# Residual rows written to the HBM result array ahead of the scatters, scatters that add, and two shared products ahead of the blocks

### What does this kernel compute?

```python
# x: layer-normed rows (x3 in the kernel), N tokens of 128
vals, idx = top_k(logits, 2); gv = softmax(vals)
gates = zeros((N, 10)).at[arange(N)[:, None], idx].set(gv)
h  = elu(einsum('nd,edh->enh', x, e_w1) + e_b1[:, None, :])      # hidden 512
eo = einsum('enh,ehd->end', h, e_w2) + e_b2[:, None, :]
y  = einsum('end,ne->nd', eo, gates)
sh = conv1d(silu(conv1d(x, sh_w1)), sh_w2) + sh_b2               # shared expert
z  = x + y + sh                                                  # x is the residual
out = h_in + layernorm(z) * ln_g + ln_b
```

### What was edited?

The residual rows `x3` are stored by SyncE's queue into the first N rows of `ys_rows` once the rows are ready (only the other N rows are filled with zeros), and every scatter adds to what stands in `ys_rows` in place of overwriting it. The fetched sum then holds the residual already, so one VectorE addition after the blocks (tiles 4 to 6) and one TensorE product with the identity ahead of the blocks (tiles 0 to 3) are gone. For tiles 0 to 3, two of the shared expert's four down products now stand ahead of the last block: chunk 0 ahead of the blocks, where the residual product was, and chunk 1 at step 3, where chunk 0 was; chunks 2 and 3 follow the last block.

```diff
--- before.py
+++ after.py
@@ -395,10 +395,12 @@
             sp.wait_ge(S("pool_cst"), 4)
             xs_fill = xs_dram.rearrange("(j p) d -> p j d", p=P)
             sp.dma_start(xs_fill[:, :, 0:D], zero_s[:].rearrange("p (o d) -> p o d", o=1).broadcast_to([P, NB, D])).then_inc(S("xs_zero"), 16)
-            ys_fill = ys_dram[0:TOP * N, :].rearrange("(j p) d -> p j d", p=P)
-            sp.dma_start(ys_fill, zero_s[:].rearrange("p (o d) -> p o d", o=1).broadcast_to([P, TOP * NT, D])).then_inc(S("ys_zero"), 16)
+            ys_fill = ys_dram[N:TOP * N, :].rearrange("(j p) d -> p j d", p=P)
+            sp.dma_start(ys_fill, zero_s[:].rearrange("p (o d) -> p o d", o=1).broadcast_to([P, NT, D])).then_inc(S("ys_zero"), 16)
             sp.wait_ge(S("ld_spare"), 16)
             sp.dma_start(xs_fill[:, :, D:XW], spare_id[:]).then_inc(S("xs_zero"), 16)
+            sp.wait_ge(S("x3T_mm"), len(LN_GROUPS))
+            sp.dma_start(ys_dram[0:N, :].rearrange("(p i) d -> p i d", i=NT), x3).then_inc(S("ys_x3"), 16)
 
             def load_weights(j):
 
@@ -524,9 +526,10 @@
                 pool.wait_ge(S("xid_done"), k + 1)
                 if k == 0:
                     pool.wait_ge(S("ys_zero"), 16)
+                    pool.wait_ge(S("ys_x3"), 16)
                 for j in range(a, min(b, NB - 1)):
                     pool.wait_ge(S("yb_done"), j + 1)
-                    pool.indirect_dma_start(ys_dram, bass.IndirectOffsetOnAxis(ap=xid[:, j:j + 1], axis=0), yb[:, j % NY, :], None)\
+                    pool.indirect_dma_start(ys_dram, bass.IndirectOffsetOnAxis(ap=xid[:, j:j + 1], axis=0), yb[:, j % NY, :], None, compute_op=ALU.add)\
                         .then_inc(S(f"ys_out{j % NY}"), 16)
             for done, k in enumerate((1, 0)):
                 pool.wait_ge(S("var_done"), 3 * len(GROUPS) + done + 1)
@@ -903,11 +906,11 @@
                 lo, hi = HALVES[hf]
                 mm(ps[Z_BANKS[hf]][:, 0:hi - lo], gatesT, b2sh_s[:, lo:hi], start=False, stop=False)
 
-            def shared_down(hf, c, opens=False):
+            def shared_down(hf, c):
 
                 pe.wait_ge(S("tsh_done"), c + 1)
                 for i in TILES[hf]:
-                    mm(z_ps[i], tsh[:, c, i * P:(i + 1) * P], wsh2_s[:, c, :], start=(opens and i == TILES[hf][0]), stop=False)
+                    mm(z_ps[i], tsh[:, c, i * P:(i + 1) * P], wsh2_s[:, c, :], start=(c == 0 and i == TILES[hf][0]), stop=False)
 
             def last_block(hf):
 
@@ -920,10 +923,10 @@
             pe.wait_ge(S("y1_done"), HC - 1)
             pe.wait_ge(S("ld_sh2"), 16)
             pe.wait_ge(S("ld_b2"), 16)
-            residual(Z_BANKS[0], x3, TILES[0])
+            shared_down(0, 0)
             block_x(0)
             block_x(1)
-            shared_down(1, 0, True)
+            shared_down(1, 0)
             block_up(0)
             for step in range(2, NB + 3):
                 if step < NB:
@@ -931,14 +934,14 @@
                 if step <= NB:
                     block_up(step - 1)
                 if step == 3:
-                    shared_down(0, 0)
+                    shared_down(0, 1)
                 if step == NB + 2:
                     second_bias(0)
                 if step >= 3:
                     block_down(step - 3)
             second_bias(1)
             for hf in (1, 0):
-                for c in range(1, HC):
+                for c in range((2, 1)[hf], HC):
                     shared_down(hf, c)
                 pe.wait_ge(S("hot_done"), 1)
                 pe.wait_ge(S("y_last"), 2)
@@ -1478,9 +1481,8 @@
             V.scalar_tensor_tensor(y_last[:, 1], yb[:, (NB - 1) % NY, :], 1.0, y_last[:, 0], ALU.mult, ALU.subtract).then_inc(S("y_last"), 1)
             sl = TILE_RANGE[1]
             dve.wait_ge(S("z_mm"), 1)
-            link(V.tensor_tensor(zt[:, sl, :], tiles3(ps[Z_BANKS[1]], len(TILES[1])), x3[:, sl, :], ALU.add))
             dve.wait_ge(S("yg_sp1"), 16)
-            link(V.tensor_tensor(zt[:, sl, :], zt[:, sl, :], yg[:, 0, sl, :], ALU.add))
+            link(V.tensor_tensor(zt[:, sl, :], tiles3(ps[Z_BANKS[1]], len(TILES[1])), yg[:, 0, sl, :], ALU.add))
             dve.wait_ge(S("yg_act1"), 16)
             link(V.tensor_tensor(zt[:, sl, :], zt[:, sl, :], yg[:, 1, sl, :], ALU.add))
             ln_stats(3, zt_t, 1)
```

### Where does the old version spend its time?

One profiled execution on the slowest core, in us unless ns is written; L12 is line 12 of the kernel. 1 busy time (PEld: TensorE's weight loads), 2 busy tenths in 40 slices (PEclk: granted clock), 3 DMA queues, 4 the chain that ended last, 5 costly groups with the idle time before them and its releaser, 6 DMA issues.

```text
span 155.2 us, 3246 instructions
## 1 busy us (share of the span) xinstructions
PE 145.1 (94%) x1091; PEld 132.1 (85%) x1091; DVE 121.4 (78%) x356; ACT 77.3 (50%) x206; POOL 85.6 (55%) x84
## 2 busy tenths in 40 slices
PE   7998898999999879999999999999999999999950
PEld 2797697999999638989999979999999999979830
DVE  0088989988965789999486567999999999895771
ACT  2224960215504989980412326677777777741030
POOL 3073799799999984006777600254544455560230
PEclk9999999999999999999999999999999999999995
DMA  4999999995970004502992149999899994104303
GB/s 158 286 396 412 295 214 270 209 124 102 184 127 2 0 0 101 106 0 33 340 347 90 54 120 320 405 361 346 293 326 309 319 314 162 38 34 136 121 0 118
DMA packets 19764, 29.37 MB, mean 189 GB/s; under 512 B 4854, under 2 KB 14198, under 8 KB 19748
## 3 DMA queue, kind: packets, MB, share of 16 engines
q1 hardware_dynamic: 16984, 21.69, 44.6%
q0 software_dynamic: 1840, 6.31, 17.5%
q10 hardware_dynamic: 924, 1.17, 2.5%
HBM read 19.94 MB, written 5.28 MB: 163 GB/s over the span
## 4 chain that ended last, share of the span: by engine, by line
PE 69%; DVE 13%; ACT 7%; POOL 7%; issue 2%; DVEq 0%; POOLq 0%
PE psum L760 17%; PE psum L788 13%; PE psum L802 12%; PE psum L910 4%; PE psum L578 4%; POOL wu_l L495 3%; PE psum L544 3%; PE psum L649 2%; DVE prod L355 2%; PE psum L775 2%; DVE es L1275 2%; DVE pv L364 1%; POOL rstd L444 1%; PE psum L843 1%; ACT x L977 1%
## 5 line engine op out<-in xcount | busy, mean ns | idle before, releaser
L529 POOL DMA_INDIRECT ys_rows<-yb,xid x22 | 21.1, 961 | 25.2 <-ACT yb L1175 25.2
L1165 ACT ACTIVATE wu<-psum,wring 128x128 f32<-128x128 f32 x92 | 26.0, 371 | 11.3 <-PE psum L788 11.3
L1462 DVE SCALAR_TENSOR_TENSOR tb<-psum,wring,wu 128x128 f32<-128x128 f32 x92 | 25.9, 344 | 0.8
L802 PE MATMUL psum<-wring,tb 128*128 128x128 f32 x184 | 24.6, 276 | 0.2 <-DVE tb L1462 0.2
L788 PE MATMUL psum<-xTb,wring 128*128 128x128 f32 x184 | 24.3, 275 | 0.1
L802 PEld LDWEIGHTS psum<-wring,tb 128*128 128x128 f32 x184 | 22.4, 192 | 1.1 <-DVE tb L1462 1.0
L788 PEld LDWEIGHTS psum<-xTb,wring 128*128 128x128 f32 x184 | 22.4, 192 | 0.3 <-issue 0.3
L519 POOL DMA_INDIRECT xs_rows<-xT_s,slot x14 | 13.8, 989 | 14.6 <-DVE slot L1395 10.6
L364 POOL TENSOR_TENSOR pv<-es,vt 128x896 f32<-128x896 f32 (+3 forms) x5 | 16.5, 3410 | 1.2 <-DVE es L1275 1.2
L760 PE MATMUL psum<-dsf_h,wu_h 128*128 128x384 f32 (+1 forms) x48 | 11.6, 352 | 0.0
L666 PE MATMUL psum<-ident_s,pv 128*128 128x128 f32 x98 | 11.3, 272 | 0.0
(11 more groups left out here) (186 smaller groups left out, 285.5 us busy)
## 6 DMA issues: line engine op xcount, KB each, us to landing
wring<-wexp SPq DMA_DIRECT2D x23, 514.0 KB, 4.8
wu<-raw POOLq DMA_DIRECT2D x2, 1536.0 KB, 11.7
raw<-wsh SPq DMA_DIRECT2D x2, 768.0 KB, 9.2
xs_rows<-zero_s SPq DMA_DIRECT2D x1, 1472.0 KB, 15.9
ys_rows<-zero_s SPq DMA_DIRECT2D x1, 896.0 KB, 17.6
xT_s<-xT SPq DMA_DIRECT2D x2, 384.0 KB, 5.5
wu<-wsh SPq DMA_DIRECT2D x1, 768.0 KB, 7.7
wu<-wu_h POOLq DMA_DIRECT2D x1, 768.0 KB, 5.7
```

The source lines that it names most:

```text
L529: pool.indirect_dma_start(ys_dram, bass.IndirectOffsetOnAxis(ap=xid[:, j:j + 1], axis=0), yb[:, j % NY, :], None)\
L802: ins = mm(y_ps(j), tb[:, j % NTT, c, :], wring[:, j % NR, W2 + c * P:W2 + (c + 1) * P], start=(c == 0), stop=(c == HC - 1))
L1165: ins = A(eb[:, j % NEB, c, :], ps[U_BANKS[j % NU]][:, c * P:(c + 1) * P], ACT.Exp, bias=wring[:, j % NR, B1 + c:B1 + c + 1])
L1462: ins = V.scalar_tensor_tensor(tb[:, j % NTT, c, :], ps[U_BANKS[j % NU]][:, c * P:(c + 1) * P], wring[:, j % NR, B1 + c:B1 + c + 1], eb[:, ...
```

### How long did it take before?

| what | us |
|---|---|
| three timed runs | 157.49, 157.82, 158.56 (median 157.82) |
| profiled execution, its own time | 157.07 |
| its span | 155.2 |
| TensorE busy | 145.1 (94%) |
| VectorE busy | 121.4 (78%) |
| GpSimd busy | 85.6 (55%) |
| ScalarE busy | 77.3 (50%) |
| start of one scatter to the start of the next, steady part | 1.90 (131.69 to 133.59) |
| first product of block 0 / end of the last block's products | 93.56 / 139.63 |

### What happened to the run time?

The edit cost 3.2% of the run time.

The changed kernel takes 162.18 us (median of six runs, 161.73 to 163.41) against 157.76 us (157.45 to 158.56): ratio 1.0315, 95% interval 1.0276 to 1.0353. The ratio is not the quotient of the two medians, which is 1.028. The profiled execution has a span of 160.0 us against 155.2.

The account below looks back on a forecast made before the run. TensorE was taken to set the end, after the last block. Its 0.9 us gain was eaten by 1.1 us for the adding scatter's read, 0.2 us more in all: likeliest 158.0 us, range 156.9 to 160.8.

Parts of the forecast that it names:

- what the adding costs at the last landing: After the last block: each scatter also reads HBM rows, delaying the last landing and the end by 1.1 us (0.5 to 2).
- TensorE's 0.9 us: After the last block: one chunk's four products, 8 of 24 records at 0.11 us each, leave TensorE's chain, saving 0.9 us.
- a VectorE addition (0.56 us) less brings nothing: After the blocks: the removed addition was done before the fetched rows came; the next one waited 0.50 us for them.
- the work ahead of the blocks evens out: Ahead of the blocks: four 128-column products replace one of 512 columns, so no time is gained or lost.
- a late fetch move the end by its lateness alone: After the last block: no slack is left, so what the read adds to the last landing goes straight to the end.
- Scatters among the blocks: Among blocks: scatters land in 4.6 us, 2.6 more bearable; over 7.2, outputs wait, about 161 us; slower by over 1%: 0.28.

### Why was the prediction wrong?

Forecast was 158.0 us (156.9 to 160.8), no change most likely; measured were 162.18 us against 157.76 (ratio 1.0315, interval 1.0276 to 1.0353). The direction of each part was seen, the size of one term was not.

**Main cause.** A scatter that adds keeps GpSimd busy for 1.55 us, one that overwrites for 0.96. One can follow another every 1.85 us. The last blocks end 1.8 and 1.3 us apart, so GpSimd falls behind, the last scatter is issued late and lands late, and all after the blocks waits for it. With the scatters overwriting and everything else of the change kept, the ratio to the kernel before was 0.9985 (0.9946 to 1.0025); with the adding alone put into the kernel before it was 1.0277 (1.0205 to 1.035). With all but the last four adding it was 0.9997 (0.9958 to 1.0036), with only the last four adding 1.037 (1.0292 to 1.0449): the last four scatters are enough for the loss, and without them there is none. With only the very last one overwriting it was 1.0292 (1.0212 to 1.0373): that scatter still started late, behind an adding one, and two copies among the blocks waited for scatters to land.

**The step that failed: what the adding costs at the last landing.** The prediction put it at 1.1 us (0.5 to 2) and counted only the read of the HBM rows. Measured, the fetches came 2.32 us later behind the last copy, ScalarE's copy of the last block's result into its buffer (3.46 against 1.14 us). This is made up of: the last scatter starting 1.32 us behind the end of its copy in place of 0.27 (1.05 more); its instruction taking 1.85 us in place of 0.96 (0.89 more, of which 0.59 are those of every adding scatter and 0.30 come to the last one alone); and the landing behind the instruction's end, 1.71 us in place of 1.32 (0.39 more). Of 2.3 us, 1.9 lie in or ahead of GpSimd's instruction, and 0.4 behind its end. That is how the trace divides them; whether GpSimd computes or waits within the longer instruction, it doesn't show. With only the last four adding, nothing was behind before them, and the last scatter still started 1.04 us after its copy: the backlog is made in the last steps. The prediction never asked whether the instruction itself gets longer, and never set its period against the block's: the 22 waits of GpSimd for a copy, 25.2 us in all before, were the slack, and the change used up most of it (four such waits, 8.3 us, were left, 7.2 of them ahead of the first scatter).

**TensorE's 0.9 us: right in size, and worth nothing here.** One chunk's products gone from the end was to give 0.9 us. With overwriting scatters the stage from the issue of the fetches to VectorE's statistics of tiles 0 to 3 took 6.59 us in place of 7.48. With the adding ones TensorE waited 3.44 us at that place, so the work taken away only lengthened the wait. It can even have cost time: with adding alone, where that work stayed, TensorE waited 2.39 us, its clock stayed at 1.00 and the stage took 7.51 us; the changed kernel waited 3.44 us, fell to 0.55 and took 9.54. These are two single executions, and the whole times don't tell the kernels apart (1.0277 and 1.0315). That a VectorE addition (0.56 us) less brings nothing was right too: the one left waited 5.05 us for the fetched rows. That the work ahead of the blocks evens out was right: the first product of block 0 started at 93.59 us in place of 93.56, and the first copy of a result at 98.72 in place of 98.68.

**Behind the fetch: not forecast.** The prediction let a late fetch move the end by its lateness alone. It cost more. The second fetches landed 5.5 us after issue in place of 4.0, and TensorE came out of its 3.44 us of waiting with a granted clock of 0.55, so that its last products took 3.61 us in place of 1.93. Filler products in that wait held the clock at 1.00 and the products at 1.98 us. Together these outweighed the 0.9 us, and the stage grew from 7.48 to 9.54 us.

**Scatters among the blocks: the right danger, the limit a little too wide.** The prediction allowed a landing of 7.2 us before a copy has to wait for its buffer, counted from a scatter that starts with its copy's end. But it starts later: one copy ended at 110.59 us, its scatter started at 111.48 and landed 6.80 us on, at 118.28, and the buffer was wanted at 117.9. That cost 0.5 us here, and up to 1.6 us in other executions with adding scatters (42.62 us from first to last copy against 41.0). With all but the last four adding, it was 0.4 us in the trace and could not be told in the time.

**Open.** Why the second fetches were slow. They took 4.0 to 4.2 us where the last four scatters overwrote, though the rows had been added to by others, and 4.6 to 5.6 us in most kernels whose last scatter was late; with only the last four adding they took 3.9 and 4.5 and the first ones were slower instead. That it goes with the late end is seen, its cause is not shown. How much of the loss a slower GpSimd makes without any adding is not measured cleanly either: 0.6 us of other work ahead of each overwriting scatter gave a ratio of 1.0279 (1.0217 to 1.0341), but that work held up VectorE as well. And the traces don't hold the whole of each timed loss: with only the last four adding, the time from the first copy of a block's result to the end is 2.2 us longer than before, where the medians differ by 5.5 us, and with adding alone 3.1 against 4.0. Both profiled executions were the fastest of their four; where the rest lies is open.

### What carries over to other kernels?

Before a GpSimd DMA is given more to do, compare the period of its instruction (duration plus the gap to the next) with the period of the work that feeds it, above all in the last few steps, where that work comes faster; an engine that was idle for almost half of the span can become the one that sets the end. When the last load comes late, price also what the waiting does to TensorE's clock. And take work off an engine at the end only where the data it will then wait for are already there: here, in the kernel before, they landed at about 145.4 us, just when the shortened work would have wanted them, so that any delay went to the end.

### What did the hardware show beside that?

An adding scatter of 128 rows of 512 bytes has 112 packets more than an overwriting one ((4304 - 1840) / 22), at the same bytes, and 0.59 us more of GpSimd's time. The Trainium skill ("DMA: Bandwidth & Descriptors", section "SWDGE vs HWDGE vs iDMA") has the descriptors of GpSimd's DMAs computed by software on its cores; if the added packets stand for added descriptors, the longer instruction agrees with it, and no run here shows that they do.

The last scatter's instruction took longer than the others of its kind: 1.85 us in place of 1.55 in the changed kernel, 2.22 with only the last four adding, and 1.30 in place of 0.96 where it overwrote behind adding ones. In each of these it ran beside the second of two VectorE operations on 128x896 fp32 elements, `h<-h,rows_s`, which comes only after the last scatter in the overwriting kernel (142.31 us against 141.84); beside the first alone, `hot<-tok_t,rows_s`, its last scatter kept its 0.96 us. In the changed kernel, with adding alone, with the filler products and with only the last four adding, the last scatter's instruction ended 0.42 to 0.43 us after that second operation did. The two in the kernel in which only the last four add:

```profile
141.56 1.09 DVE L1477 SCALAR_TENSOR_TENSOR hot<-tok_t,rows_s 128x896 fp32r<-128x896 f32 x1
...
142.57 1.08 DVE L1479 SCALAR_TENSOR_TENSOR h<-h,rows_s 128x896 f32<-128x896 f32 x1
```

The Trainium skill ("SBUF — State Buffer", section "SBUF: two separate sides") says that GpSimd is locked out of the port pair that it shares with VectorE, and can't write the descriptors of its DMAs, while VectorE runs an operation in a 2-port mode; and that one with two inputs in SBUF takes the pair only against a GpSimd operation that reads SBUF. The lengthening agrees with such a lock in kind. No run here shows which of the two cases this is, and none moved that VectorE operation away, so it is not shown as the cause.

The clock did not follow the length of TensorE's wait alone: after 3.44 us of waiting the granted clock was 0.55, after 2.39 us (adding alone) the products ran at 1.00, and after 1.85 us (only the last four adding) they took 2.93 us in a window with 0.65:

```profile
150.10:153.10 3.00, 3.00 (x5) 1.44 (x6) 2.34 (x12) 0.34 (x2) 0.91 (x1) 0.65 0.01 3
```
